# Two maxima over partitions by transposes on VectorE instead of 4-byte transfers, and a later load of the second head pair

**Profiler page.** The page is one execution under the profiler, slowest core; times in us unless marked ns, Lnnn a source line. Parts: engine busy times, 40 slices in busy tenths (PEclk is TensorE's granted clock), DMA queues, the critical chain, the costliest instruction groups (busy, mean ns, idle before and its releaser), DMA issues.

```text
span 1989.1 us, 27898 instructions; the slowest of 8 cores (1969.0 to 1989.1 us)
## 1 busy us (share of the span) xinstructions
PE 1826.1 (92%) x8691; PEld 659.2 (33%) x8864; DVE 1216.1 (61%) x1633; ACT 1506.8 (76%) x1661; POOL 236.8 (12%) x320
## 2 busy tenths in 40 slices
PE   6998999889999999999999997777799999999998
PEld 3443333333333333333333332111122222234443
DVE  5773786545555454555555445888867588656643
ACT  6753455478998989999899989999999999940000
POOL 0000000001111111111111111112112122210000
PEclk9998999899999999999999999999999999999999
DMA  6864455643335343533353326778889999676531
GB/s 189 213 174 100 139 140 157 189 164 113 116 107 172 109 122 107 171 121 106 117 176 112 107 70 214 238 228 233 267 277 294 310 316 296 206 198 210 167 114 69
DMA packets 165747, 344.56 MB, mean 173 GB/s; under 512 B 53732, under 2 KB 66020, under 8 KB 163556
## 3 DMA queue, kind: packets, MB, share of 16 engines
q1 hardware_dynamic: 146660, 287.95, 46.7%
q0 software_dynamic: 18944, 54.81, 10.4%
HBM read 195.62 MB, written 134.35 MB: 166 GB/s over the span
## 4 chain that ended last, share of the span: by engine, by line
PE 63%; ACT 28%; DMA 4%; issue 2%; DVE 2%; SPq 0%; POOL 0%; DVEq 0%; ACTq 0%; POOLq 0%
ACT pt L850 24%; PE P L649 16%; PE P L724 8%; PE P L666 8%; PE P L702 8%; PE P L607 7%; PE P L704 6%; PE P L585 4%; ACT gtmp L858 3%; PE P L741 3%; PE P L642 1%; PE P L620 1%; DMA ks<-kb 1%; DMA gin<-gate_scr 1%; DMA wvT<-wqkvT 1%
## 5 line engine op out<-in xcount | busy, mean ns | idle before, releaser
L850 ACT ACTIVATE pt<-P,scbc 128x1024 bf16<-128x1024 f32 x1024 | 1091.8, 1257 | 50.9 <-PE P L668 48.5
L666 PE MATMUL P<-ktq 64*128 64x512 bf16 x1024 | 389.4, 380 | 93.2 <-ACT pt L850 58.8
L649 PE MATMUL P<-x_q,wT 128*128 128x512 bf16 x1487 | 409.3, 382 | 11.0 <-ACT eb L828 7.3
L704 PE MATMUL P<-pt,vpair 128*128 128x512 bf16 x1024 | 389.1, 380 | 12.7 <-issue 10.3
L668 PE MATMUL P<-ktq 64*128 64x512 bf16 x1024 | 396.5, 387 | 0.0
L702 PE MATMUL P<-pt,vpair 128*128 128x512 bf16 x952 | 371.4, 390 | 1.9 <-DVE ev L1121 1.4
L1090 DVE TENSOR_REDUCE amx<-eb 128x1 f32<-128x512 f32 x192 | 130.1, 682 | 347.6 <-ACT eb L828 347.5
L666 PEld LDWEIGHTS P<-ktq 64*128 64x128 bf16 x1024 | 94.6, 92 | 535.8 <-issue 531.5
L649 PEld LDWEIGHTS P<-x_q,wT 128*128 128x128 bf16 x1536 | 148.6, 99 | 186.9 <-issue 23.3
L607 PE MATMUL P<-xnT,wqkT 128*128 128x512 bf16 x751 | 175.8, 385 | 2.8 <-DVE vst L908 1.5
L702 PEld LDWEIGHTS P<-pt,vpair 128*128 128x128 bf16 x1024 | 97.9, 96 | 236.8 <-issue 236.5
(11 more groups left out here) (109 smaller groups left out, 1814.9 us busy)
## 6 DMA issues: line engine op xcount, KB each, us to landing
up_scr<-eb SPq DMA_DIRECT2D x96, 256.0 KB, 3.2
gate_scr<-eb SPq DMA_DIRECT2D x96, 256.0 KB, 3.0
gin<-gate_scr SPq DMA_DIRECT2D x48, 512.0 KB, 5.5
t_scr<-gout SPq DMA_DIRECT2D x48, 512.0 KB, 3.9
gin<-t_scr SPq DMA_DIRECT2D x48, 512.0 KB, 10.6
gout<-up_scr SPq DMA_DIRECT2D x48, 512.0 KB, 11.6
t_scr<-gtmp SPq DMA_DIRECT2D x48, 512.0 KB, 8.7
gst<-t_scr SPq DMA_DIRECT2D x96, 256.0 KB, 4.8
```

The lines of the kernel that those rows point to most:

```text
L649: m = pe.matmul(bank, wT[k % 3][:, c, :], x_q[:, c, a * 512:(a + 1) * 512], start=(c == 0), stop=(c == ND - 1))
L666: pe.matmul(sc[:, 0:QB], b[0:64, j * 128:(j + 1) * 128], b[0:64, q0:q0 + QB], start=True, stop=True, tile_position=(0, 0))
L704: m = pe.matmul(acc[:, QB:2 * QB], vb[:, j, 64:192], pt[j % 4][:, QB:2 * QB], start=(j == 0), stop=(j == NK - 1))
L850: act.activation(pt[j % 4], (P0, P1)[j % 2], AF.Exp, bias=scbc[:, 8 + pp:9 + pp], scale=0.125)._wait_ge(S_("score_pe"), g + 1) \
```

**Timings so far.**

| what | before |
|---|---|
| median of three runs | 1987.83 us |
| the profiled execution: its time / span of its slowest core (core 6) | 1990.18 / 1989.1 us |
| spans of the eight cores | 1969.0 to 1989.1 us |
| busy over the span: PE, ACT, DVE, POOL | 92%, 76%, 61%, 12% |
| PE busy / granted clock, 150 to 210 us | 49.37 of 60 us / 0.89 |
| PE busy / granted clock, 210 to 368 us | 154.91 of 158 us / 1.00 |
| PE busy / granted clock, 368 to 407 us | 28.03 of 39 us / 0.89 |
| PE busy / granted clock, 480 to 600 us | 118.79 of 120 us / 1.00 |
| chain that ended last, by engine | PE 63%, ACT 28%, DMA 4%, DVE 2%, no releaser 2% |

**Computes.**

```python
xn = layernorm(x)
# attention, 16 heads of 64, over 4096 keys, with rotary embedding
q, k, v = rope(xn @ Wq.T + bq), rope(xn @ Wk.T + bk), xn @ Wv.T + bv
s = softmax(q @ k.T / 8) @ v @ Wo.T + bo
# feed-forward in simulated quantization
act_qdq(t): scale = max(max(abs(t)) / 32767, 1e-12)   # ONE scale for the whole tensor
            return clip(round(t / scale), -32768, 32767) * scale
xq   = act_qdq(xn)
up   = act_qdq(xq @ dequant4(w_up).T)                 # 3072 wide, weights in blocks of 32
gate = act_qdq(xq @ dequant4(w_gate).T)
gate = act_qdq(gate * round16(sigmoid(gate)))
out  = x + s * silu(act_qdq(gate * up) @ dequant4(w_down).T)
```

**Patch.** Both maxima over partitions are now taken by a VectorE transpose in blocks of 32 by 32 and a reduction. For `xn` four values (instead of 128) go out and are spread to all partitions, each of which makes the scale for itself; the second round of transfers is gone. For the score bounds the two transfers `bsum_out` and `bsum_in` are gone, VectorE makes them right behind the norms. Three stores of job results stand ahead of the wait for the bounds, two more ahead of the wait for their transfer. The second pair of heads is loaded at store 28 instead of behind the bounds. ScalarE copies jobs 0 and 1 before it squares unit 46.

```diff
@@ SyncE
-        sp.wait_ge(S_("bound_dve"), 3)
-        sp.dma_start(red_scr[8:9, 0:16], nkq[0:16, 14:15]).then_inc(S_("bsum_out"), 16)
-        store_gu(0)
-        store_gu(1)
-        sp.wait_ge(S_("bsum_out"), 16)
-        sp.dma_start(scal[0:1, 32:48], red_scr[8:9, 0:16]).then_inc(S_("bsum_in"), 16)
-        for n in range(2, 8):
+        for n in range(3):
             store_gu(n)
-        sp.wait_ge(S_("bound_dve"), 5)
+        sp.wait_ge(S_("bound_dve"), 6)
         sp.dma_start(red_scr[9:10, 0:8], scal[0:1, 56:64]).then_inc(S_("bound_out"), 16)
-        store_gu(8)
+        store_gu(3)
+        store_gu(4)
         sp.wait_ge(S_("bound_out"), 16)
         sp.dma_start(scbc[:, 8:16], red_scr[9:10, 0:8].broadcast_to((128, 8)),
                      allow_slow_non_contiguous=True).then_inc(S_("bound_in"), 16)
-        load_pair(1)
-        for n in range(9, 4 * NUG):
+        for n in range(5, 4 * NUG):
+            if n == 28:
+                load_pair(1)
@@ GpSimd
-        reduce_and_spread(pool, "xs", stat[:, 6 * NT:6 * NT + 1], 1, 4, 2, 2, scbc[:, 0:2])
+        max_and_spread(pool, "xs", 1, 4)
@@ ScalarE
-        square(NU - 2)
         job_copy(0)
         job_copy(1)
+        square(NU - 2)
@@ VectorE, behind the last values
-        dve.tensor_reduce(stat[:, 6 * NT:6 * NT + 1].unsqueeze(2), stat[:, 3 * NT:4 * NT].unsqueeze(1),
-                          AX.X, ALU.max)._wait_ge(S_("xn_absmax"), NT).then_inc(S_("xs_final"), 1)
+        def col_max(name, dst, src, sem, n):     # moved up; was there for the later scales
+            dve.tensor_reduce(dst, src, AX.X, ALU.max)._wait_ge(S_(sem), n).then_inc(S_(name + "_col"), 1)
+            dve.transpose(rdt, rdx)._wait_ge(S_(name + "_col"), 1).then_inc(S_(name + "_col"), 1)
+            dve.tensor_reduce(rmx.unsqueeze(2), rdt.unsqueeze(1), AX.X, ALU.max) \
+                ._wait_ge(S_(name + "_col"), 2).then_inc(S_(name + "_final"), 1)
+        col_max("xs", rdx[:, 0:1].unsqueeze(2), stat[:, 3 * NT:4 * NT].unsqueeze(1), "xn_absmax", NT)
@@ xs_scale, behind unit 3
-            dve.wait_ge(S_("xs_in"), 16)
-            dve.tensor_reduce(scal[0:1, 0:1].unsqueeze(2), mrow[0:1, 0:128].unsqueeze(1),
-                              AX.X, ALU.max).then_inc(S_("xs_dve"), 1)
+            dve.wait_ge(S_("xs_spread"), 16)
+            dve.tensor_reduce(scbc[:, 1:2].unsqueeze(2), mbc[:, 0:4].unsqueeze(1), AX.X, ALU.max) \
+                .then_inc(S_("xs_dve"), 1)
...
@@ bounds, behind the last norms
-        dve.tensor_add(nkq[0:16, 14:15], nkq[0:16, 12:13], nkq[0:16, 13:14]) \
+        dve.tensor_add(rdx[0:16, 0:1], nkq[0:16, 12:13], nkq[0:16, 13:14]) \
             ._wait_ge(S_("bound_dve"), 2).then_inc(S_("bound_dve"), 1)
+        dve.transpose(rdt[0:32, :], rdx[0:32, :])._wait_ge(S_("bound_dve"), 3) \
+            .then_inc(S_("bound_dve"), 1)
+        s2 = rdt[0:1, 0:16].rearrange("o (h two) -> o h two", two=2)
+        dve.tensor_max(scal[0:1, 48:56], ...)        # both moved here from behind the maximum of job 7
+        dve.tensor_scalar(scal[0:1, 56:64], scal[0:1, 48:56], -0.502 / 8.0, -0.01, ...)
```

More of the change, by code:

```diff
@@ L130, in build_core @@
     sFx = sb("sFx", [128, 128], F32)
-    mrow = sb("mrow", [1, 256], F32)
+    xsb = sb("xsb", [128, 2], BF16)
     srow = [sb(f"srow{i}", [128, 8], F32) for i in range(2)]
@@ L259, in build_core @@
     step_of_T = {q: job_step.get(job_no["T", q], -1) for q in range(NQ_W)}
[L262 to L275, removed]
     def max_and_spread(eng, name, n, row):
@@ L988, in xs_scale @@
         def xs_scale():
-            dve.wait_ge(S_("xs_in"), 16)
-            dve.tensor_reduce(scal[0:1, 0:1].unsqueeze(2), mrow[0:1, 0:128].unsqueeze(1),
-                              AX.X, ALU.max).then_inc(S_("xs_dve"), 1)
-            dve.tensor_scalar(scal[0:1, 1:2], scal[0:1, 0:1], 1.0 / QMAXI, 1e-12, ALU.mult, ALU.max) \
+            dve.wait_ge(S_("xs_spread"), 16)
+            dve.tensor_reduce(scbc[:, 1:2].unsqueeze(2), mbc[:, 0:4].unsqueeze(1), AX.X, ALU.max) \
+                .then_inc(S_("xs_dve"), 1)
+            dve.tensor_scalar(scbc[:, 1:2], scbc[:, 1:2], 1.0 / QMAXI, 1e-12, ALU.mult, ALU.max) \
                 ._wait_ge(S_("xs_dve"), 1).then_inc(S_("xs_dve"), 1)
-            dve.tensor_copy(xqb[0:1, 0:1], scal[0:1, 1:2])._wait_ge(S_("xs_dve"), 2) \
+            dve.tensor_copy(xsb[:, 0:1], scbc[:, 1:2])._wait_ge(S_("xs_dve"), 2) \
                 .then_inc(S_("xs_dve"), 1)
-            dve.tensor_copy(scal[0:1, 2:3], xqb[0:1, 0:1])._wait_ge(S_("xs_dve"), 3) \
+            dve.tensor_copy(scbc[:, 0:1], xsb[:, 0:1])._wait_ge(S_("xs_dve"), 3) \
                 .then_inc(S_("xs_dve"), 1)
-            dve.reciprocal(scal[0:1, 3:4], scal[0:1, 2:3])._wait_ge(S_("xs_dve"), 4) \
-                .then_inc(S_("xs_scale"), 1)
+            dve.reciprocal(scbc[:, 1:2], scbc[:, 0:1])._wait_ge(S_("xs_dve"), 4) \
+                .then_inc(S_("xs_dve"), 1)
         def xq_a(m):
@@ L1003, in xq_a @@
             if m == 0:
-                dve.wait_ge(S_("xs_spread"), 16)
+                dve.wait_ge(S_("xs_dve"), 5)
             else:
@@ L1083, in dve_program @@
             .then_inc(S_("bound_dve"), 1)
-        dve.tensor_add(nkq[0:16, 14:15], nkq[0:16, 12:13], nkq[0:16, 13:14]) \
+        dve.tensor_add(rdx[0:16, 0:1], nkq[0:16, 12:13], nkq[0:16, 13:14]) \
             ._wait_ge(S_("bound_dve"), 2).then_inc(S_("bound_dve"), 1)
+        dve.transpose(rdt[0:32, :], rdx[0:32, :])._wait_ge(S_("bound_dve"), 3) \
+            .then_inc(S_("bound_dve"), 1)
+        s2 = rdt[0:1, 0:16].rearrange("o (h two) -> o h two", two=2)
+        dve.tensor_max(scal[0:1, 48:56], s2[:, :, 0:1].squeeze(2), s2[:, :, 1:2].squeeze(2)) \
+            ._wait_ge(S_("bound_dve"), 4).then_inc(S_("bound_dve"), 1)
+        dve.tensor_scalar(scal[0:1, 56:64], scal[0:1, 48:56], -0.502 / 8.0, -0.01,
+                          ALU.mult, ALU.add)._wait_ge(S_("bound_dve"), 5) \
+            .then_inc(S_("bound_dve"), 1)
         def gu_max(n):
@@ L1101, in dve_program @@
                 q += 1
[L1102 to L1109, removed]
         def norm_rcp(ci):
@@ L1137, in dve_program @@
                 out_copy(ci)
[L1139 to L1143, removed]
         def scale_of(name, n, sc, inv):
```

**Effect.** The kernel needs nearly the same time, 0.27% less.

The changed kernel takes 1981.01 us, the median of 8 executions, beside 1985.36 us for the kernel before, executed in turn with it. The ratio is 0.9973, with a 95% interval of 0.9961 to 0.9986: faster by about 0.27%, 5.4 us. A later series gave 0.9976 (0.9963 to 0.9989). In some executions a die (four of the eight cores) ran at a lower clock: the two medians include them, every ratio leaves them out, and means over many executions take undisturbed dies only.

The account below looks back on a forecast made before the run. TensorE was taken to set the pace from projection to attention, its losses there moving the end. Terms of 6, 1.5 and 2.1 us made about 9.6; 9 came off 1987.83, giving 1979 us, range 1971 to 1986.

Parts of the forecast that it names:

- the sum: Projection to first Exp: 6 + 1.5 + 2.1, about 9.6 us; 9 us taken off after some returns as new waits.
- the first stall: Projection, first half swap: held behind the column of 128 values until 173.04 us; should mostly go with four values out.
- 6 us come back from the projection stage: Projection, 150 to 210 us: of about 10.6 us TensorE idle plus some 5 us at half clock, 6 us back.
- strongest way to slower: Projection: 1.5 MB of weight loads hold the first swaps as long as both stalls together; 1993 us; slower given 0.05.
- The weight loads hold up swaps once, instead of a second time: Projection: the three weight loads start some 20 us earlier and hold up swaps only once; counted within the 6 us.
- the second stall: Projection, later half swap: 8.23 us, ending at 203.13, behind the three weight loads issued at 191.95.
- that term: Projection stage: 6 us expected back from two stalls of the half swaps.
- The first store, issued 5 us sooner, still lands behind the pair: Ahead of attention: ScalarE's 7.99 us wait for the first store, queued behind the first pair's 3 MB, shrinks by 1.5 us.
- The Exp waits 2.10 us for the bounds: Ahead of attention, after the last job copy: the Exp's wait for the bounds goes whole, 2.1 us.
- The second pair, loaded later, has no price: Load of the second pair of heads: falls where buffers leave slack, so it costs nothing.

**Why the prediction was right, and where its steps were wrong.**

The prediction named 1979 us in a range of 1971 to 1986 and a gain of 9 us. Measured were 1981.01 us and, side by side with the kernel before, a ratio of 0.9973 (0.9961 to 0.9986), about 5.4 us. Direction and range hold; the sum was too large. Its ground, that what TensorE loses ahead of attention moves the end, holds too: the first Exp to the last took 1349.4 us before and 1349.2 after, and from there to the last matmul it was 222.8 us on every core of both kernels.

**The main cause of the gain** is that columns of 4-byte values, one per partition, no longer go out to memory ahead of transfers that engines wait for. Two such columns are gone (four values of one of them still go), and each held something different.

*The column of 16 bound sums* stood ahead of the first store of a job result. With it there, the store was in 15.4 us after the load of the first pair had been issued; in the changed kernel 13.3 us (means of 8 cores). The stretch from the last projection matmul to the first Exp fell from 43.3 to 40.3 us (means of 8 cores). With the bounds' part of the change alone the stretch is 40.2 us and the ratio 0.9976 (0.9958 to 0.9994). With nothing changed but the order of the queue, the column behind the first three stores, the stretch is 41.2 us, so the column's place accounts for about 2 of the 3 us; what brought the third was not separated. In the time that order alone did not show: 0.9997 (0.9976 to 1.0017).

*The column of 128 maxima of `xn`* held the first half swaps of the rotary embedding, on some cores for much longer than on others, and the three weight loads behind it held a later swap once more: the projection stage took 197.1 us on the quickest core and 208.9 on the slowest. After the change the weight loads alone hold the swaps, and it is 199.4 to 203.9 us. The mean hardly moved (202.2 to 201.3), the slow cores are gone, and the slowest core is the metric. TensorE's clock has a part in it: before, five cores paused for 4.5 to 6.3 us behind the first stall and were granted 0.89 to 0.97 from 150 to 210 us, while the three quickest paused for 1 us at most and kept 1.00; after, every core pauses there, for 2.2 to 5.5 us, and gets 0.94 to 0.97. The slow end gained, and the quick end lost. With the maximum of `xn` changed alone the mean core gained 0.4 us, the deviation between cores fell from 7.3 to 5.0 us, and the ratio was 0.9980 (0.9965 to 0.9996). Since either part alone measures about as much as both, how they add stays open.

Step by step:

- *The first stall should mostly go; with the second, 6 us come back from the projection stage.* This step failed: the first stall stayed, 9.41 us on the slowest core after 11.29. That the swaps were held by the 128 tiny values is borne out: with four values, and the weight loads kept back, VectorE used the first swapped half 5.5 us after ScalarE's first output of the stage (`kb`), on each core between 5.3 and 5.8, where the kernel before took 7.4 to 13.3. But the change also set the three weight loads free 28.6 us sooner on the slowest core, at 163.34 instead of 191.95 us, and they fell on the same swaps: 11.0 us instead of 10.5 on the mean of cores. When the loads were kept back until units 4, 8 and 12, the stage fell from 201.3 to 195.5 us and the ratio from 0.9973 to 0.9934. So the 6 us were there, and the change gave them back in its own next transfers. The prediction had this mechanism as its strongest way to slower, but priced it as long as both stalls together; it cost about as much as the first.
- *The weight loads hold up swaps once, instead of a second time.* Right: the second stall, 8.23 us on the slowest core and 5.1 to 5.8 on the others, is gone; in the profile after, the longest later wait of a swap in that stage is 4.5 us on any core.
- *The size of that term* was read from the slowest core of one execution. Between the two slowest cores profiled the stage did fall, from 208.9 to 202.6 us. The other seven cores before had less to lose (197.1 to 206.3), and a median over executions does not always meet such a core: the profiled execution before took 1990.18 us, the median beside the changed kernel 1985.36.
- *The first store, issued 5 us sooner, still lands behind the pair: 1.5 us.* Right in size (2.1 us), wrong in its reason. With the stores of the changed kernel put back behind the bounds, and issued 6.0 us behind the pair's load on the mean of cores instead of 1.4, the first store was in at 12.9 us, no later than 13.3. What was gained is the column that had stood ahead of it. In the kernel before, with the column put behind the first stores, the store was in at 13.5 us too.
- *The Exp waits 2.10 us for the bounds, and that goes whole.* It went, but only core 6, the slowest, had it; core 0 waited 0.15 us, the others not at all, and the mean of eight cores is 0.28 us. This term was mis-sized for the same reason as the first.
- *The second pair, loaded later, has no price.* Nothing speaks against it: attention takes 1349.4 us before and 1349.2 after, first Exp to last, means of 8 cores. It was not changed alone.

The Trainium skill's page "DMA: Bandwidth & Descriptors", section "Queues, rings and completion order", says that the increment which tells of a landed transfer is an ordered write, and waits for every earlier write of the same transfer engine, from whichever queue. The trace agrees as far as it reaches: in the kernel before, the column's landing releases GpSimd at 172.80 us and the swap's releases VectorE at 173.04, on core 0 at 165.19 and 165.4, and likewise within 0.4 us on all eight cores, though the two come from different queues. That the increments are what waits, no run here shows.

**What to carry to other kernels.**

A maximum over partitions that goes to memory as a column of 4-byte values is paid for by its neighbours: look at what lands just behind it, and take it by a transpose of 32 by 32 blocks and a reduction instead (0.21 us for the transpose here). When a change makes a transfer ready sooner, ask at once what stands behind it in that queue and on whom it will fall, and give those transfers a place of their own. When the metric is the slowest of several cores, read each term on all of them: a stall that one core has is worth its length only as far as the next slowest core.

**What the runs showed of the hardware that was not expected.**

- A column of 16 values (64 bytes) delays the store queued behind it by about 2 us (15.3 and 15.4 us from the pair's load to the first store's landing, against 12.9 to 13.9 without it), while 8 values in one row, in the same place, show no delay (12.9 us).
- A column of 128 values took 9.9 to 15.8 us to land in the kernel before, and held swaps of another queue as long. Why some cores stood at the lower end and others at the upper, with the same program, stays open; over three kernels with that column the first swap came 7.4 to 8.9 us or 11.6 to 15.7 us after the first `kb`, with nothing between. Of these 24 cores the eight whose column left before 155.3 us are all at the lower end, and the eleven whose column left after 156.3 us all at the upper; the five between are mixed.
- Pauses of TensorE of 2.2 to 5.5 us near 170 us, on all eight cores of the changed kernel, were followed by a granted clock of 0.5 (1.2 GHz) for some microseconds (0.53 from 175 to 180 us on core 3). In the repeated run of the same kernel one core paused for 2.54 us and stayed at 1.00. With the weight loads kept back there was no pause over 0.4 us, and the stage ran at 1.00 on all cores.
